# A propagated state's product and tanh, moved in the order of TensorE and ScalarE

**Profile.** One profiled execution on the slowest core, in us unless ns is written; L12 is line 12 of the kernel. 1 busy time (PEld: TensorE's weight loads), 2 busy tenths in 40 slices (PEclk: granted clock), 3 DMA queues, 4 the chain that ended last, 5 costly groups with the idle time before them and its releaser, 6 DMA issues.

```text
span 745.7 us, 24969 instructions
## 1 busy us (share of the span) xinstructions
PE 714.3 (96%) x10580; PEld 673.6 (90%) x10580; DVE 515.2 (69%) x1190; ACT 418.3 (56%) x1072; POOL 399.7 (54%) x493
## 2 busy tenths in 40 slices
PE   9999969599999999999999999999999999999995
PEld 9999969234499999999999999999999999999994
DVE  3686982274367777777777777777777777777774
ACT  2333323900156666666666666666666666666663
POOL 1400750141056666666666666666676667657664
PEclk9999989899999999999999999999999999999998
DMA  9974216344310101101010101101010101100010
GB/s 364 382 236 134 85 57 215 125 173 172 144 56 17 51 17 44 45 23 45 17 44 18 51 17 45 45 24 44 17 46 16 52 16 45 44 3 30 3 38 22
DMA packets 44239, 56.40 MB, mean 76 GB/s; under 512 B 2912, under 2 KB 36448, under 8 KB 43104
## 3 DMA queue, kind: packets, MB, share of 16 engines
q1 hardware_dynamic: 43552, 53.75, 20.3%
q10 hardware_dynamic: 576, 1.06, 0.4%
HBM read 29.63 MB, written 25.17 MB: 73 GB/s over the span
## 4 chain that ended last, share of the span: by engine, by line
PE 86%; DVE 6%; ACT 2%; DMA 2%; issue 2%; SPq 1%; POOL 1%; POOLq 0%; ACTq 0%; DVEq 0%
PE bank L675 86%; ACT bank L408 2%; DVE X L555 1%; DMA x_rows<-X 1%; DVE h_hi L582 1%; DVE W_hi L499 1%; DVE h_lo L609 1%; DVE p_state L582 1%; DMA E<-x_rows 1%; DVE E L560 0%; SPq L233 0%; DVE mod L570 0%; ACT hT L403 0%; ACT outT L408 0%; POOL x_lo L385 0%
## 5 line engine op out<-in xcount | busy, mean ns | idle before, releaser
L675 PE MATMUL bank<-x_hi,W_hi 128*128 128x128 f16 x1536 | 219.5, 219 | 4.0 <-POOL x_lo L385 2.6
L675 PE MATMUL bank<-x_hi,W_lo 128*128 128x128 f16 x1536 | 219.5, 219 | 0.0
L675 PE MATMUL bank<-h_hi,W_hi 128*128 128x128 f16 x1340 | 185.7, 219 | 0.8
L675 PE MATMUL bank<-h_hi,W_lo 128*128 128x128 f16 x1340 | 185.6, 219 | 0.0
L675 PEld LDWEIGHTS bank<-x_hi,W_hi 128*128 128x128 f16 x1536 | 150.2, 98 | 5.5 <-POOL x_lo L385 3.0
L675 PEld LDWEIGHTS bank<-x_hi,W_lo 128*128 128x128 f16 x1536 | 150.3, 98 | 0.0
L675 PE MATMUL bank<-x_lo,W_hi 128*128 128x128 f16 x1536 | 148.5, 219 | 0.0
L408 ACT ACTIVATE bank<-bank,small,undo_sum 128x128 f32<-128x128 f32 x286 | 106.2, 428 | 69.6 <-PE bank L675 68.7
L675 PEld LDWEIGHTS bank<-h_hi,W_hi 128*128 128x128 f16 x1340 | 130.7, 98 | 3.4 <-DVE h_hi L582 3.4
L675 PE MATMUL bank<-h_lo,W_hi 128*128 128x128 f16 x1340 | 129.7, 219 | 3.5 <-DVE h_lo L609 3.5
L675 PEld LDWEIGHTS bank<-h_hi,W_lo 128*128 128x128 f16 x1340 | 131.1, 98 | 0.0
(11 more groups left out here) (88 smaller groups left out, 1319.2 us busy)
## 6 DMA issues: line engine op xcount, KB each, us to landing
l_rows<-mod SPq DMA_DIRECT2D x32, 256.0 KB, 2.0
L1T<-l_rows SPq DMA_DIRECT2D x64, 128.0 KB, 2.1
x_rows<-X SPq DMA_DIRECT2D x30, 256.0 KB, 3.0
E<-x_rows SPq DMA_DIRECT2D x30, 256.0 KB
out_x<-X SPq DMA_DIRECT2D x15, 512.0 KB, 2.7
X<-in_x SPq DMA_DIRECT2D x3, 2048.0 KB, 26.0
E<-in_w SPq DMA_DIRECT2D x1, 1792.0 KB, 17.3
E<-in_w SPq DMA_DIRECT2D x1, 1536.0 KB, 12.1
```

Of the source, the lines that this page charges most:

```text
L675: return nc.tensor.matmul(dst, lhsT, rhs, start=start, stop=True, skip_group_check=True)
```

**Starting point.**

| | before |
|---|---|
| median of 3 runs | 748.54 us |
| profiled execution, its own time | 747.47 us |
| its span | 745.7 us |
| TensorE matmul busy | 714.3 us (96%) |
| VectorE busy | 515.2 us (69%) |
| ScalarE busy | 418.3 us (56%) |
| GpSimd busy | 399.7 us (54%) |
| granted TensorE clock, mean | 0.988 |

**Computes.**

```python
# third layer: one step, do_prop at t = 3, 7, ..., 59 (15 times in 64 steps)
comb = concatenate([x_t, h]); z = sigmoid(comb @ Wz + bz); r = sigmoid(comb @ Wr + br)
h_cand = tanh(concatenate([x_t, r * h]) @ Wh + bh)
h_new = (1 - z) * h + z * h_cand              # the layer's output of this step
h_next = where(prop, tanh(h_new @ Wp + bp), h_new)   # the state into the next step
# fourth layer: one step
hidden, output = split(sigmoid(concatenate([x_t, h]) @ w_W + w_b))
memory = x_t @ wx_W + wx_b + hidden * (h @ wh_W + wh_b)
h_new = output * h + (1 - output) * tanh(memory)
x = x + layer0(x); x = x + layer1(x); x = x + layer2(x); x = x + layer3(x)
```

**Patch.** TensorE makes P's product, in the steps that propagate, ahead of r's input product of the next step. ScalarE makes P's tanh ahead of the cast of x3 to its high half. In the other steps nothing differs.

```diff
@@ scalar
                 if t < T:
-                    act.wait_ge(x3_ready, t + 1)
-                    nc.scalar.activation(x3_hi[:, t % 2, :], flat(X[:, t, :, :]), ACT.Copy).then_inc(x3_hi_ready, 1)
                     if props(t):
                         act.wait_ge(p_sum, nth_prop(t))
                         gate(pT, P_ps, ACT.Tanh, SP, bp, p_ready)
+                    act.wait_ge(x3_ready, t + 1)
+                    nc.scalar.activation(x3_hi[:, t % 2, :], flat(X[:, t, :, :]), ACT.Copy).then_inc(x3_hi_ready, 1)
                 if s >= 0:
                     act.wait_ge(mem_ready, s + 1)
                     gate(mT, mem, ACT.Tanh, SM, bx, m_ready)
@@ tensor
                     part(OUT_ps, fused_at(1, 1), h3_hi, h3_lo, 0, 12).then_inc(out_sum, 1)
-                if t + 1 < T:
-                    reset_input(t + 1)
                 if t < T and props(t):
                     pe.wait_ge(prop_hi, nth_prop(t))
                     part(P_ps, block_at(P0), h2_hi, h2_lo, 0, 8, True)
                     pe.wait_ge(prop_lo, nth_prop(t))
                     part(P_ps, block_at(P0), h2_hi, h2_lo, 8, 12).then_inc(p_sum, 1)
+                if t + 1 < T:
+                    reset_input(t + 1)
                 if t + 1 < T:
                     update_input(t + 1)
                     candidate_input(t + 1)
```

**After the run.** Run time went down by 1.1%.

The changed kernel takes 740.55 us (median of 6 runs, 738.66 to 741.97) against 748.54 us (746.74 to 750.86): the ratio is 0.989, with a 95% interval from 0.9865 to 0.9914. That is 8.0 us less. All ratios are of fast runs: in the second set of runs, made for the experiments, one run with TensorE's move alone (2585.61 us) and one of the kernel before (824.04 us) were slow and are left out of them.

The account below looks back on a forecast made before the run. TensorE was taken to bound the recurrent stage, with about 9.3 us of waits to be had. Keeping 0.62 - 0.05 - 0.06 = 0.51 us a step, times 15 = 7.7 us, gave 741.0 us, range 739.0 to 743.2.

Parts of the forecast that it names:

- What bounds the kernel there: Recurrent stage: TensorE's fixed product order bounds it; only holes are 0.2 and 0.4 us waits before the step after propagation.
- That P's product can go first: TensorE, propagating steps: P's product can start at 698.58; eight products issue until 699.03, with 0.05 us new waiting allowed.
- When the tanh starts: ScalarE, propagating steps: after outT ends at 699.60, tanh starts at about 699.62 in place of 700.13, 0.51 us earlier.
- What stays of the waits: TensorE before the next step: the high half's wait is gone, the low half's shrinks to about 0.06 us.
- The copy of x3, the third layer's result, to its high half: ScalarE, after the tanh: x3's halves come about 0.5 us or more later, but TensorE reads them over 1 us on.
- the feared slowdown to about 751 us: Next step's first x3 product: held up by, for example, 0.7 us, 15 steps give the gain back; chance of slower 0.02.

**Why the prediction was right, and where it missed.**

The main cause: in the 15 steps that propagate, TensorE's weight loads stood idle for 0.62 us, waiting for the high and the low half of the propagated state. The change starts the tanh that makes this state 0.61 us earlier, so that both waits vanish. Measured from the start of outT, the two activations of the fourth layer's output gate on ScalarE, the tanh starts at 0.73 us in place of 1.34. The change pays 0.06 us a step for it, a new wait in P's product, which feeds the tanh, for the low half of h2, the state ahead of the propagation. Over the 14 periods between the first and the last propagation the trace shows 468.40 - 460.60 = 7.8 us; 15 such steps make 8.4 us, and the medians differ by 748.54 - 740.55 = 8.0 us.

What bounds the kernel there: right. The prediction said that TensorE's order of products sets the time and that the only holes are the waits for the propagated halves, 0.2 + 0.4 us a step. With both orders as before and TensorE reading the state ahead of the propagation in the next step, and so not waiting, the stretch ran with no idle time of the weight loads and the kernel took 738.65 us.

That P's product can go first: right. The first eight matmuls of P overlap the making of h2's low half, and 0.05 us of new waiting was allowed; it was 0.06 us.

When the tanh starts: this step missed in size. The prediction held that ScalarE would be in outT until the end of its row and so set the tanh 0.83 us after outT's start, a gain of 0.51 us. In the trace it is 0.73 us, 0.08 us ahead of the end of outT's row, a gain of 0.61 us. Rows of ScalarE that follow one another overlap in this trace: the two activations of outT are 0.45 us each and 0.81 us together, and the tanh and the copy of x3 behind it overlap by 0.08 us too. The Trainium skill, page "ScalarE: Activation LUTs", section "What ACT_TABLE_LOAD costs", puts the overlap of successive activations at about 93 ns; these rows agree, with 0.08 to 0.09 us. P's sum came when the prediction said, 0.91 us after the gates' last product (691.53 to 692.44) where it had 0.92, and the tanh starts 0.03 us behind it. By the overlap within outT, ScalarE comes free an estimated 0.02 us after P's sum, so which of the two lets the tanh go is not shown.

What stays of the waits: the prediction left 0.06 us of waiting for the propagated low half. As the tanh came 0.1 us sooner than it reckoned, the half was there 0.11 us ahead of its reader's start, and that term is zero. Of the 0.1 us only this 0.06 counts, as there was no more wait to remove. The net gain of a step in the trace is 0.56 us and not 0.51, so the sum should have been 8.4 us and not 7.7. The 741.0 us forecast was 0.45 us above the measured 740.55, which the spread of the runs (738.66 to 741.97) does not tell apart.

The copy of x3, the third layer's result, to its high half: right, the later halves hold nothing up. In the last propagating step x3's low half ends 2.80 us after the gates' last product (691.53 to 694.33) in place of 2.45 (698.58 to 701.03), 0.35 us later. TensorE begins the product of x3 at 695.62, 1.29 us behind that end, so the feared slowdown to about 751 us had nothing behind it; of the waits of weight loads for x3's low half the only one left, 2.5 us in the last step, is there before and after.

Both moves were needed, though not as evenly as it looks. With ScalarE's move alone the kernel took 749.21 us against 749.27: the tanh still waited for P's sum. With TensorE's move alone it took 746.18 us: the copy of x3 then held the tanh, but it let it go 0.14 us sooner than P's sum had. With P's product behind half of r's input product, and the tanh ahead of the copy, it took 743.97 us. The gain follows the start of the tanh.

**What to carry to other kernels.**

When an operation has two releasers that come close together, read both times and move both. Moving only the one that comes last gains about the distance between the two: here P's sum came 0.14 us after the copy let go, and moving it alone gained 0.16 us a period against 0.56 with both moves. Moving only the other gains nothing (749.21 us against 749.27). On an engine whose rows overlap, as ScalarE's do here by 0.08 to 0.09 us, take for that distance the spacing from start to start, not the end of a row. A bound on what can be won, here the idle time of the weight loads between the first and the last propagation, tells when an order is done: 8.7 us before and 0.9 us after.

**What the runs showed of the hardware.**

The last step holds a hole that is the same in all six kernels profiled, TensorE waiting 2.3 us for the low half of x3. In the profiled execution of the kernel before the granted clock stayed at 1.00 behind it. In the changed kernel's it fell to the lower level, 1.2 GHz, about 0.5 us after the work went on (0.50 from 727.6 to 730.8 us), and came back at about 730.9 us. The changed kernel's rows there:

```profile
726.92 0.23 PE L675 MATMUL bank<-x_hi,W_hi 128*128 128x128 f16 x1 [2.33 <-POOL x_lo L385]
...
727.69 0.31 PE L675 MATMUL bank<-x_hi,W_hi 128*128 128x128 f16 x1
...
728.54 0.63 PE L675 MATMUL bank<-x_lo,W_hi 128*128 128x128 f16 x4
```

Before and after, in the stretch just behind the hole (span of the stretch, busy us and instructions of each engine, granted clock, DMA):

```profile
734.30:736.50 2.20, 1.96 (x35) 1.97 (x36) 1.63 (x4) 0.00 (x0) 1.06 (x2) 1.00 0.03 7
```

```profile
726.70:728.90 2.20, 1.98 (x24) 1.98 (x25) 1.61 (x4) 0.00 (x0) 1.06 (x2) 0.68 0.04 7
```

And the chain that ended last, for the 72 matmuls behind the hole, before and after:

```profile
734.54 4.21 PE bank L675 x72
```

```profile
726.92 5.83 PE bank L675 x72
```

The clock cost 5.83 - 4.21 = 1.6 us there. Together with a first p_state that lies 0.2 us later, this is why the two profiled spans differ by 6.0 us and not by the 7.8 of the stretch between the propagations. It does not go with the change: in the one profiled execution of each, the 72 matmuls took 5.83 us with TensorE's move alone, 5.80 with ScalarE's alone, 5.83 without the waits for the propagated state and 4.21 with P's product half way. What decides it from one execution to the next was not tried.

With TensorE not waiting for the propagated state, at the full clock, 8,236 matmuls, each with a weight load of its own, ran in 459.60 us, 55.8 ns apart; at the lower clock they are 106 ns apart (eight from 727.69 to 728.54). The Trainium skill, page "TensorE: Matmul & The Clock Gate", section "Wait — 56ns, not 53.3ns?", has 55.6 and 106.7 ns for 128 columns, and the trace agrees. Its section "Back-to-back issue gap" puts a stream of weight load and matmul pairs at about 81 ns for 128 columns; that differs from the 55.8 ns measured here, and the measurement decides.
